# Graph layers and experts on one core: the experts' scales taken in two tiles, and four buffers for their weights

## The diff under test

The sums and the bounds of the experts' weights are no longer taken at one point between two tiles, where ScalarE and VectorE both went through the whole exchange. ScalarE says that the squares are done ahead of tile 18, VectorE sums them behind its step of tile 18, ScalarE reads the bounds in tile 19 after batch 8, and VectorE works out the scales behind its step of tile 19. Chunks of expert weights have four input buffers rather than two. The first four loads are issued by GpSimd early, after the tile of zeros is set, and the load of a chunk of the next expert is issued as soon as the same chunk of this expert is split. The fourth buffer overlaps the place of the experts' second bias table, and the tile of zeros moves there too, so the load of that table now waits for the fills that read the zeros. The same numbers are computed, and the same bytes are moved.

```diff
--- before.py
+++ after.py
@@ -84,6 +84,7 @@
 Q_DVE = 4
 SCALE_AT, HIGH_AT = (1, 8), (4, 11)
 SQUARE_AT = (9, 13)
+BOUND_AT = 8
 XT_AT, Y_AT, YW_AT = 4, 3, 5
 WE = 4 * 2048
 NW = 4 * NE
@@ -162,7 +163,7 @@
 
 
         work = sb("work", [P, 2 * 6656], F16)
-        w_in = [part(work, i * 2048, 1024, F32) for i in range(2)]
+        w_in = [part(work, o, 1024, F32) for o in (0, 2048, 4096, 10240)]
         w_hl = [part(work, 6144 + i * 2048, 2048) for i in range(2)]
         xl = [part(work, i * 1024, 1024).rearrange("p (h c) -> p h c", h=2) for i in range(2)]
         xT = [part(work, 2048 + i * 1024, 1024).rearrange("p (b n) -> p b n", b=4) for i in range(2)]
@@ -172,7 +173,7 @@
         eb2b = part(work, 9216, NE * D, F32).rearrange("p (e c) -> p e c", e=NE)
         etab = [part(work, 2048 + i * 2 * NE * NF, NE * NF, F32, 1).rearrange("p (e f) -> p e f", e=NE)
                 for i in range(2)]
-        zrow = part(work, 4096, 4 * D).rearrange("p (h c) -> p h c", h=2)
+        zrow = part(work, 12288, 4 * D).rearrange("p (h c) -> p h c", h=2)
         mfill = part(work, 0, 4 * FT, I32, META_P).rearrange("p (k f c) -> p k f c", k=2, c=2)
 
         crow = part(work, 0, COARSE, I32, GP)
@@ -362,7 +363,7 @@
         s_zeros = sem("s_zeros")
         s_fill = sem("s_fill")
         s_tab = sem("s_tab")
-        s_win_w = [sem(f"s_win_w{i}") for i in range(2)]
+        s_win_w = [sem(f"s_win_w{i}") for i in range(4)]
         s_whl_out = [sem(f"s_whl_out{i}") for i in range(2)]
         s_early = sem("s_early")
         s_late = [sem(f"s_late{i}") for i in range(NE - EARLY)]
@@ -545,6 +546,8 @@
                 sp.dma_start(wts[:, e, :], split_d[e]).then_inc(s_early, 16)
             for i in range(2):
                 sp.wait_ge(s_whl_out[i], 16 * NW // 2)
+            sp.wait_ge(s_none, 16 * 2)
+            sp.wait_ge(s_fill, 16 * FILLS)
             sp.dma_start(eb2b, eb2.rearrange("e c -> (e c)").rearrange("(a n) -> a n", a=1).to_broadcast(
                 [P, NE * D])).then_inc(s_eb2, 16)
             with sp.If(bad < 1):
@@ -661,33 +664,30 @@
             pool.partition_all_reduce(violr[:, :], viol[:, :], P, RADD).then_inc(s_violr, 1)
             low_x(NX - 1)
             pool.memset(zrow, 0.0).then_inc(s_zeros, 1)
-            pool.wait_ge(s_ssum, 2)
-            pool.partition_all_reduce(ssall[:, 4:7], ssum[:, 4:7], P, RADD).then_inc(s_ssall, 1)
-
-
             def load_w(e, w):
-                pool.dma_start(wview(w_in[w % 2], w), wchunk(e, w)).then_inc(s_win_w[w % 2], 16)
+                pool.dma_start(wview(w_in[w], w), wchunk(e, w)).then_inc(s_win_w[w], 16)
 
             def split_w(e, w, last=False):
 
                 pool.wait_ge(s_high, 4 * e + w + 1)
                 pool.nop().then_inc(s_alone_pool, 1)
-                pool.tensor_tensor(w_hl[w % 2][:, 1024:2048], w_in[w % 2], w_hl[w % 2][:, 0:1024], ALU.subtract
+                pool.tensor_tensor(w_hl[w % 2][:, 1024:2048], w_in[w], w_hl[w % 2][:, 0:1024], ALU.subtract
                                    ).then_inc(s_low, 1)
                 pool.wait_ge(s_low, 4 * e + w + 1)
                 pool.dma_start(split_d[bass.ds(e, 1), :, w * 2048:(w + 1) * 2048].rearrange("a p n -> (a p) n"),
                                w_hl[w % 2]).then_inc(s_whl_out[w % 2], 16)
                 if not last:
-                    load_w(e + w // 2, (w + 2) % 4)
-
-            pool.wait_ge(s_scales_e, 1)
-            load_w(0, 0)
-            load_w(0, 1)
+                    load_w(e + 1, w)
+
+            for w in range(4):
+                load_w(0, w)
+            pool.wait_ge(s_ssum, 2)
+            pool.partition_all_reduce(ssall[:, 4:7], ssum[:, 4:7], P, RADD).then_inc(s_ssall, 1)
             with pool.Fori(0, NE - 1) as e:
                 for w in range(4):
                     split_w(e, w)
             for w in range(4):
-                split_w(NE - 1, w, last=w >= 2)
+                split_w(NE - 1, w, last=True)
 
             pool.wait_ge(s_flag, 1)
             bad = pool.value_load(flag[0:1, 0:1], min_val=0, max_val=1)
@@ -858,9 +858,11 @@
             act.wait_ge(s_ssall, 1)
             act.activation(bound[:, 0:4], ssall[:, 0:4], ACT.Sqrt).then_inc(s_bound, 1)
 
-            def expert_bounds():
+            def expert_squares_done():
                 act.wait_ge(s_wraw_used, NW)
                 act.nop().then_inc(s_ss, 1)
+
+            def expert_bounds():
                 act.wait_ge(s_ssall, 2)
                 act.activation(bound[:, 4:7], ssall[:, 4:7], ACT.Sqrt).then_inc(s_bound, 1)
 
@@ -878,11 +880,13 @@
                                cps[j % 2][:, 0:SUB * KW].rearrange("p (s a n) -> p a s n", s=SUB, n=GRP), ACT.Copy
                                ).then_inc(s_evac, 1)
 
-            def step1(t, slot, build=True, post=True, expert=None, half=0, first=False, squares=None):
+            def step1(t, slot, build=True, post=True, expert=None, half=0, first=False, squares=None, bounds=False):
 
                 for j in range(BPT):
                     if build:
                         evac(t + 1, 1 - slot, j)
+                    if bounds and j == BOUND_AT:
+                        expert_bounds()
                     if post and j == T_AT:
                         t_copy(t - 1, 0)
                     if expert is not None and j in SCALE_AT:
@@ -894,16 +898,16 @@
 
             def scale_w(e, w):
 
-                act.wait_ge(s_win_w[w % 2], 32 * e + 16 * (w // 2) + 16)
+                act.wait_ge(s_win_w[w], 16 * e + 16)
                 scale = scl[:, S_E1:S_E1 + 1] if w < 2 else scl[:, S_E2:S_E2 + 1]
-                act.activation(w_in[w % 2], w_in[w % 2], ACT.Copy, scale=scale).then_inc(s_scaled, 1)
+                act.activation(w_in[w], w_in[w], ACT.Copy, scale=scale).then_inc(s_scaled, 1)
 
             def high_w(e, w, first=False):
 
                 if not first:
                     act.wait_ge(s_whl_out[w % 2], 32 * e + 16 * (w // 2))
                 act.wait_ge(s_scaled, 4 * e + w + 1)
-                act.activation(w_hl[w % 2][:, 0:1024], w_in[w % 2], ACT.Copy).then_inc(s_high, 1)
+                act.activation(w_hl[w % 2][:, 0:1024], w_in[w], ACT.Copy).then_inc(s_high, 1)
 
             act.wait_ge(s_flag, 1)
             bad = act.value_load(flag[0:1, 0:1], min_val=0, max_val=1)
@@ -916,16 +920,16 @@
                 act.wait_ge(s_adj_out[0], 16)
                 step1(1, 1)
 
-                def pair(i, squares, high=False, first=False):
+                def pair(i, squares, high=False, first=False, bounds=False):
                     for k in range(2):
                         act.wait_ge(s_acc[0], 2 * i + k)
                         act.wait_ge(s_adj_out[1 - k], 16 * (i + k))
                         step1(2 * i + k, k, expert=i - NE - 2 if high else None, half=k, first=first,
-                              squares=i - 1 if squares else None)
+                              squares=i - 1 if squares else None, bounds=bounds and k == 1)
                 with act.Fori(1, NE + 1) as i:
                     pair(i, True)
-                expert_bounds()
-                pair(NE + 1, False)
+                expert_squares_done()
+                pair(NE + 1, False, bounds=True)
                 act.wait_ge(s_scales_e, 1)
                 pair(NE + 2, False, high=True, first=True)
                 with act.Fori(NE + 3, 2 * NE + 2) as i:
@@ -1428,7 +1433,7 @@
                                                  op0=ALU.mult, op1=ALU.subtract))
                 dve.nop().then_inc(s_wsplit, 1)
 
-            def expert_scales():
+            def expert_sums():
 
                 dve.wait_ge(s_ss, 2)
                 dve.tensor_copy(ssum[:, S_G:S_G + 1], ss[:, 6:7])
@@ -1436,6 +1441,9 @@
                 for k in range(2):
                     last = dve.tensor_reduce(ssum[:, S_E1 + k:S_E1 + k + 1], sw[:, k], mybir.AxisListType.XY, ALU.add)
                 last.then_inc(s_ssum, 1)
+
+            def expert_scales():
+
                 dve.wait_ge(s_bound, 2)
                 scales(S_E1, S_G + 1, S_E1, S_G, 16.1)
                 ch.link(dve.tensor_scalar(cc[:, 3:4], inv[:, S_E1:S_E1 + 1], 1.0 / XSCALE, None, ALU.mult))
@@ -1543,8 +1551,11 @@
                         assert ch.n == 12
                     ch.at(m + 12 * (b - a))
                 steps(1, NE + 1)
+                step1(2 * (NE + 1), 0)
+                expert_sums()
+                step1(2 * (NE + 1) + 1, 1)
                 expert_scales()
-                steps(NE + 1, (NT - 1) // 2)
+                steps(NE + 2, (NT - 1) // 2)
                 step1(NT - 1, 0, build=False)
                 degree(NT - 1, acc[0][:, ONE:ONE + 1], NT)
                 mean(NT - 1, 0, 0)
```

## The program it belongs to

```python
# x (6250, 256) f32; src, dst: 206250 edges, sorted by dst
def sage_conv(x, src, dst, W_l, b_l, W_r):
    summed = segment_sum(take(x, src), dst)
    deg = segment_sum(ones, dst)
    return (summed / max(deg, 1)) @ W_l + b_l + x @ W_r

n = layernorm(x)
h = relu(sage_conv(n, src, dst, W1_l, b1, W1_r))
x = x + sage_conv(h, src, dst, W2_l, b2, W2_r)

n = layernorm(x)
top_w, top_i = top_k(n @ Wg + bg, 2)          # 8 experts
top_w = softmax(top_w)
w_dense = sum(one_hot(top_i, 8) * top_w[..., None], axis=1)
for e in range(8):                            # W1 (8, 256, 1024), W2 (8, 1024, 256)
    g = gelu(n @ W1[e] + b1[e])
    x = x + w_dense[:, e:e + 1] * (g @ W2[e] + b2[e])
```

## The kernel as it stood

| | before |
|---|---|
| median of 3 runs | 2254.5 us (2252.92 to 2254.87) |
| the profiled execution, its own time | 2253.21 us |
| its span | 2251.7 us |
| TensorE matmuls busy (PE) | 2055.7 us, 91% |
| VectorE busy (DVE) | 1482.2 us, 66% |
| ScalarE busy (ACT) | 1113.2 us, 49% |
| GpSimd busy (POOL) | 573.3 us, 25% |

### Profiler output for the unedited kernel

How to read it: one execution, slowest core, us unless ns; L and a number is a source line. 1 busy time by engine, 2 the same in 40 slices (tenths; PEclk the granted TensorE clock), 3 DMA queues, 4 the chain that set the end, 5 groups by cost and what they waited for, 6 DMA issues and landing times. The chain is left out here.

```text
span 2251.7 us, 64268 instructions
## 1 busy us (share of the span) xinstructions
PE 2055.7 (91%) x21169; PEld 1809.5 (80%) x21170; DVE 1482.2 (66%) x4192; ACT 1113.2 (49%) x2040; POOL 573.3 (25%) x475
## 2 busy tenths in 40 slices
PE   0189999989999999999999999999499999999996
PEld 0068888878888888888888888888399999999996
DVE  4886776678778777344444444444477777777775
ACT  5756666567777555233333333333244444444442
POOL 3600000035554000032222332222222222222222
PEclk9999999999999999999999999999799999999998
DMA  8326766468888454275545545454533333333332
GB/s 190 117 102 221 265 237 249 170 240 301 304 295 299 175 207 163 104 231 156 154 153 164 167 155 156 152 154 149 203 62 49 49 47 47 51 47 48 49 48 33
DMA packets 178546, 346.91 MB, mean 154 GB/s; under 512 B 39277, under 2 KB 150253, under 8 KB 165189
## 3 DMA queue, kind: packets, MB, share of 16 engines
q1 hardware_dynamic: 135637, 262.20, 35.4%
q0 software_dynamic: 35088, 67.25, 13.0%
q10 hardware_dynamic: 7776, 16.91, 2.0%
HBM read 164.28 MB, written 182.03 MB: 154 GB/s over the span
## 5 line engine op out<-in xcount | busy, mean ns | idle before, releaser
L1041 PE MATMUL bank<-arena 128*128 128x256 f16 x4802 | 1107.0, 273 | 0.0
L1039 PE MATMUL bank<-arena 128*128 128x257 f16 (+1 forms) x4802 | 1106.9, 273 | 0.0
L1039 PEld LDWEIGHTS bank<-arena 128*128 128x128 f16 x4802 | 469.6, 98 | 46.9
L1041 PEld LDWEIGHTS bank<-arena 128*128 128x128 f16 x4802 | 468.5, 98 | 44.8
L877 ACT ACTIVATE arena<-bank 128x392 f16<-128x392 f32 x784 | 376.6, 498 | 247.2 <-PE bank L1029 243.1
L997 ACT ACTIVATE work<-bank,eb1T,cc 128x256 f32<-128x256 f32 x448 | 252.8, 564 | 329.1 <-PE bank L1255 328.3
L1255 PE MATMUL bank<-work,arena 128*128 128x256 f16 x2688 | 367.4, 273 | 2.6 <-ACT work L989 2.6
L1271 PE MATMUL bank<-arena,work 128*128 x2688 | 366.2, 273 | 0.4 <-DVE work L1759 0.4
L1029 PE MATMUL bank<-onehots 128*128 128x98 f16 x3136 | 273.0, 210 | 37.4 <-DVE onehots L1455 29.0
L1455 DVE TENSOR_TENSOR onehots<-iota,keyt 128x1024 f16<-128x1024 f16 x392 | 291.8, 744 | 10.4 <-PE bank L1029 3.7
L754 POOL DMA_INDIRECT out_nodes<-work,ml x112 | 174.5, 1558 | 461.4 <-DVE work L1744 433.2
(11 more groups left out here) (198 smaller groups left out, 1921.5 us busy)
## 6 DMA issues: line engine op xcount, KB each, us to landing
adj_d<-arena SPq DMA_DIRECT2D x47, 1568.0 KB, 5.5
arena<-adj_d SPq DMA_DIRECT2D x47, 1568.0 KB, 6.5
xs_d<-work SPq DMA_DIRECT2D x42, 1280.0 KB, 11.2
arena<-in_L_ffn_W SPq DMA_DIRECT2D x32, 512.0 KB, 4.8
work<-in_L_ffn_W POOLq DMA_DIRECT2D x32, 512.0 KB, 8.4
split_d<-work POOLq DMA_DIRECT2D x32, 512.0 KB, 7.0
work<-xs_d SPq DMA_DIRECT2D x56, 256.0 KB, 2.7
arena<-split_d ACTq DMA_DIRECT2D x5, 2048.0 KB, 13.3
```

The source lines that it names most:

```text
L1039: pe.matmul(into[:, 0:width], block, table[:, a, 0:width], start=(a == 0), stop=False, skip_group_check=True)
L1041: last = pe.matmul(into[:, 0:D], block, table[:, a, LO[layer]:LO[layer] + D], start=False, stop=(a == NT - 1), skip_group_check=True)
```

## Expected

TensorE was taken to bound the kernel where the change acts. 4.16 + 1.45 + 5.36 + 2.2 = 13.2 us, less 1 us (store) and 0.5 us (VectorE's delayed tile): about 12 us, so 2242.5 us, range 2239.5 to 2247.

## Measured

New time over old: 0.9959, so close to no change.

| | before | after |
|---|---|---|
| median | 2254.5 us (5 runs, 2251.85 to 2255.11) | 2244.27 us (5 runs, 2242.58 to 2246.34) |
| ratio after / before | | 0.9959, 95% interval 0.9948 to 0.997 |
| the profiled execution, its own time | 2253.21 us | 2244.27 us |
| its span | 2251.7 us | 2242.8 us |

What follows compares the result with a forecast made beforehand.

Steps and rivals of the forecast that it cites:

- The halt for the experts' scales: At the experts' bounds and scales: TensorE's 4.16 us stop and 1.45 us from half clock behind it should all go.
- The wait for the third chunk: First expert's third chunk, loaded only after the first split: TensorE's 5.36 us stop and 2.2 us from half clock go.
- the store's term: Wait for the store of the first split, buffer free at about 475 us, wanted at about 474: 1 us left.
- that VectorE's chain for the scales fits into the lead that a ring of eight one-hot tiles gives: At the divided scales: VectorE hardly waits and its chain fits the lead; 0.5 us deducted for VectorE's delayed next tile.
- that the steady split tiles stay as they were: From 500 to 700 us: almost no gain; TensorE's 9.3 us of one-hot waits and GpSimd's 80.5 us of subtractions stay.
- The strongest way to no gain: Earlier loads and scales' chain take VectorE's lead; many short half-clock stops return, about 2257 us; chance within 0.2%: 0.06.

## Looking back

### Why the prediction was right, with two of its steps wrong

The kernel was predicted 12 us faster, at 2242.5 us within 2239.5 to 2247, and measured 2244.27 us, 10.2 us faster by the medians. Counted by ScalarE's copy of the turned tile, which every tile has, the profiled executions of the two kernels differ by 8.84 us at the end of layer 2. The main cause is that two long stops of TensorE, of 4.16 and 5.36 us, and the stretches at half clock behind them are gone: 5.42 us are won in one tile and 7.09 us in another, 12.5 us in all, of which 0.88 and 3.0 us are given back in later tiles (0.2 us more are won behind them). TensorE's work is unchanged (21169 matmuls, 2055.7 and 2054.2 us busy).

- **The halt for the experts' scales** was put at a stop of 4.16 us and 1.45 us for 2.9 us at half clock, 5.61 us. Measured by the copies, 5.42 us are won at tile 18, and the granted clock between 418 and 421 us is 1.00 where it was 0.50. With this part of the change alone, the kernel won the same 5.43 us there. GpSimd's reduction over the partitions was a small part of the price: it takes 0.43 us both before and after.
- **The wait for the third chunk** was put at 5.36 us of stop and 2.2 us at half clock, less 1 us for the wait for the store behind it. Measured: 7.09 us won in that one tile, against 6.56 forecast. TensorE's stops in this tile fell from 7.80 to 2.84 us in sum, and no half clock is left. The size of the store's term was not right: that wait is 0.40 us of ScalarE's time, and no stop of TensorE can be told to come from it. The tile still lasts 18.89 us, 1.75 us longer than the next one (17.14) and 2.2 us longer than the one behind that (16.68); GpSimd's first two subtractions follow one another there, and beside each an operation of VectorE is long (2.22 and 2.66 us instead of 0.28 and 0.56). That the buffers and early loads removed the stop is shown by the kernel that had only the halt's part of the change: there a stop of 4.33 us stayed, with the granted clock at 0.50 behind it (474 to 477 us). No run separates the buffers from the earlier loads.
- **Wrong: that VectorE's chain for the scales fits into the lead that a ring of eight one-hot tiles gives.** At a tile's end VectorE's lead is shorter than that: the relu of the tile before, which it takes up ahead of its one-hot tiles for batch 14, holds it until TensorE's dense product at batch 9 (idle 3.55 us in front of it). The 1.5 us chain behind the last batch became a wait of 0.71 us on TensorE, and 0.88 us were given back, where 0.5 us were allowed. With the chain moved into the idle time in front of the relu, and the bounds read seven batches earlier, these 0.88 us were won back.
- **Wrong: that the steady split tiles stay as they were.** The argument was that the change keeps GpSimd's subtractions and TensorE's 9.3 us of waits per 200 us. It kept their number, not their phase. Odd split tiles grew from 16.66 to 17.12 us, even ones from 16.56 to 16.68, and 3.0 us were given back up to tile 31. In an odd tile (an expert's third and fourth chunks) the load issued behind the third chunk's split is now of another kind, 0.78 instead of 0.53 us on GpSimd, and begins 0.04 us earlier in the tile; VectorE's max beside it takes 0.60 instead of 0.37 us, so its next copy of keys begins 0.2 us behind GpSimd's subtraction instead of just ahead of it and lasts 2.22 instead of 0.28 us; TensorE's wait grows from 0.83 to 1.29 us. In an even tile the max takes 0.40 instead of 0.29 us beside an issue and TensorE's wait grows from 0.73 to 0.84 us. The kernel before had the same collision once, on the way to tile 35's copy: a load issue of 0.76 us that began 0.38 us ahead of the max, the max at 0.47, the copy of keys at 2.23, TensorE's wait at 1.15 us; in the changed kernel that one is gone, which gave 0.40 us. With four buffers but the old order of later loads the growth was gone (16.57 and 16.70 us, 2241.19 us in total). With the lead of an expert kept and only that one load issued a split later, the tiles lasted 16.57 and 16.59 us and the total was 2238.83 us. So the issue at that place is the cause, and the lead of the loads is not; whether its kind or its 0.04 us earlier start decides is not separated by any run. In those two runs 11.1 and 12.4 us of the gain are left at tile 36, in the changed kernel 9.1 us; without this collision the change comes near the 12 us forecast. By the copies the forecast of 12 us was missed by about 3 us, nearly all of it this term, which the forecast put at nothing. The 10.2 us of the medians look closer by luck: the five runs of the kernel before had a median 1.8 us above that of 13 later ones.
- **The strongest way to no gain** was that the earlier loads and the chain leave VectorE without its lead, so that many short stops return, each with a stretch at half clock. Half of that happened: the short stops came, 0.5 us longer in every second tile, but the granted clock stayed at 1.00 from 500 to 700 us, with no stop there over 1.29 us.
- **The two parts are not a sum of two separate ones**, as the forecast took them. With the halt divided and the old two buffers, the copies show 4.0 us won instead of 5.4: the scales come at 444 us, just ahead of the first split, the loads that wait for them come too late (ScalarE waits 1.30 us, TensorE 1.17). The early loads of the change hide this.

That a VectorE operation that starts just behind the start of GpSimd's subtraction ends only behind its end could be read from the kernel before: one-hot operations of 2.40 us instead of 0.68. The Trainium skill, GPSIMD Engine Reference, section 8 (Key points), states the reason: GpSimd shares its SBUF interfaces with VectorE and contends with VectorE instructions in a two-port mode or with two SBUF inputs. The trace agrees for an operation with two inputs, 0.68 made 2.40 us; the copy, 0.28 made 2.22 us, has one input, and its mode stands in no row. That the sharing is also behind the max held by a load's issue is inferred from the overlap of the two rows; the runs show that without an issue beside it the max takes 0.29 us.

### What to carry to other kernels

When an engine has idle time in a tile, find where in the tile it lies: here a chain of 1.5 us cost nothing in front of the wait and 0.88 us behind it, so ask what the engine waits for next and not how deep its ring is. Behind a long stop of TensorE count also the stretch at half clock; here, by the 1.45 and 2.2 us read from the kernel before, they were over a quarter of what the stops cost. Where VectorE and GpSimd share a tile tightly, moving one DMA issue of GpSimd by a fraction of a microsecond can decide which VectorE operation meets the next GpSimd one; compare the lengths of the single tiles before and after, not only the waits' total.

### What the runs showed of the hardware that was not expected

- Issuing a load of 512 KB on GpSimd takes 0.53 to 0.55 us when each partition's part is one piece of 4 KB and 0.76 to 0.79 us when it is four of 1 KB, where VectorE does not hold it. VectorE's max of 128x256 takes 0.29 us without an issue beside it, 0.37 to 0.40 beside the short one, and 0.60 beside the long one when the issue begins 0.29 us ahead of it. In the kernel before, an issue of the long kind that began 0.23 us ahead of the max left it at 0.29 us and took 0.83 us itself. An issue of the short kind that began 0.20 us ahead took 0.62 us and left the max at 0.29. The engine that comes first seems to hold the other; that rule is inferred from these rows, and at 0.23 to 0.24 us both outcomes stand in them. The case of the kernel before:

```profile
504.29 0.83 POOL L669 DMA_DIRECT2D work<-in_L_ffn_W  x1
504.52 0.29 DVE L1485 TENSOR_SCALAR arena<-tmp 128x256 f32 x1 [0.16 <-DVE tmp L1481]
```

- VectorE's copy of keys, or its first one-hot operation behind it, ends only behind the end of GpSimd's subtraction when it starts just behind the subtraction's start, however short it is (0.28 made 2.22 us, 0.68 made 2.40 us). It is the other way round where the subtraction starts amid one-hot operations that follow one another: the one at 470.99 us took 3.72 us, and the one-hot operations beside it kept their 0.56 and 0.69 us. In the steady tiles one of the two subtractions is of each sort, 2.14 to 2.27 us and 4.14 to 4.24 us.
- GpSimd's first subtraction starts at 459.07 us although its input is written at 451.40 us (the round of 1.05 us begins at 450.35); a change of its configuration stands at 451.6 us, and the 7.5 us between show no instruction. The kernel before shows the same 7.5 us (456.2 to 463.69), the four other kernels 7.1 to 7.8 us. The Trainium skill, GPSIMD Engine Reference, section 2.1 (Instruction dispatch), tells of about 6 us, without a visible instruction, for the first call of freshly loaded code; here the gap is 1.1 to 1.8 us longer. The input of the second subtraction is written at 459.17 us, so the first two follow one another, and the change leaves it so.
